# Last feed-forward: routing masks from 32 rows of the array, and the first quadrant's mask issued beside the second's

### What is the reference?

```python
def _L0_ffn_ref(x, w_router, b_router, w1, b1, w2, b2):
    prob = softmax(xf @ w_router + b_router)
    _, idx = jax.lax.top_k(prob, TOP_K)                # 4 of 16 blocks
    mask = (idx[:, :, None] == jnp.arange(N_BLOCKS)).any(axis=1)
    h = relu(jnp.einsum('nd,ebd->neb', xf, w1b) + b1b[None])
    y = jnp.einsum('neb,ebd,ne->nd', h, w2b, mask) + b2
```

### What does the change do?

The choice of each half of the tokens is laid out twice in `left_outT`: group g in the 16 rows from 32g and again in those from 32(g + 2). A mask reads 32 rows of it, and not all 128: the first quadrant's from row 0, the second's from row 64, the other two from row 32. The first quadrant's mask is issued behind products 6 and 3, directly ahead of the second's, and the count that releases the first quadrant's sum goes with it.

```diff
--- before.py
+++ after.py
@@ -1429,9 +1429,12 @@
 
         def product_count(q, which):
 
+            moe = plan[q // 2][1]
             if q % 2 == 0:
-                return 7 * q + ((1, 5, 2, 6, 3, 7).index(which) + 1 if which != 4 else 11)
-            return 7 * (q - 1) + (1, 5, 2, 6, 0, 3, 7, 4).index(which) + 7
+                order = (1, 5, 2, 6, 3, 7) if moe else (1, 5, 6, 2, 3, 7)
+                return 7 * q + (order.index(which) + 1 if which != 4 else 11 if moe else 10)
+            order = (1, 5, 2, 6, 0, 3, 7, 4) if moe else (1, 5, 6, 0, 2, 3, 7, 4)
+            return 7 * (q - 1) + order.index(which) + 7
 
         def copy_count(q, which):
             return 3 * q + ((1, 5, 6).index(which) + 1)
@@ -1552,9 +1555,10 @@
                                         first and c == 0, last and c == 1, not first)
                 return mm
 
-            def mask(bank, half, g, sub, f, first):
-                at = BLOCKS * (2 * half + g) + FC * (sub - MOE_SUBS) + f
-                return pe.matmul(bank[:], shut[:, at:at + 1].to_broadcast([P, P]), left_outT[half][:], start=first, stop=True, skip_group_check=bank is not ps_2)
+            def mask(bank, half, g, sub, f, first, again=0):
+                at = BLOCKS * (g + 2 * again) + FC * (sub - MOE_SUBS) + f
+                rows = slice(SEQ * (g + 2 * again), SEQ * (g + 2 * again + 1))
+                return pe.matmul(bank[:], shut[rows, at:at + 1].to_broadcast([SEQ, P]), left_outT[half][rows, :], start=first, stop=True, skip_group_check=bank is not ps_2)
 
             def operand(n, i, o):
                 if n and opens[n] and not i:
@@ -1594,12 +1598,8 @@
                     if q:
                         pe.wait_ge(s["added"], add_count(q - 1, 11 if moe else 22))
                     mm = product(q, ps_2, A12, B21, True, moe)
-                    if not moe:
-                        if not i and opens[n]:
-                            pe.wait_ge(s["shut_done"], 1)
-                            pe.wait_ge(s["leftT_done"], 2 * half + 2)
-                        mm = mask(ps_2, half, 0, sub, 2 * i, False)
-                    mm.then_inc(s["product_done"], 1)
+                    if moe:
+                        mm.then_inc(s["product_done"], 1)
                     operand(n, i, S2)
                     pe.wait_ge(s["copied"], copy_count(q, 1))
                     product(q, chain_bank(q), S2, T2, False, True).then_inc(s["product_done"], 1)
@@ -1610,7 +1610,11 @@
                     pe.wait_ge(s["copied"], copy_count(q, 5))
                     mm = product(q, ps_5, S4, B22, False, moe)
                     if not moe:
-                        mm = mask(ps_5, half, 0, sub, 2 * i + 1, False)
+                        if not i and opens[n]:
+                            pe.wait_ge(s["shut_done"], 1)
+                            pe.wait_ge(s["leftT_done"], 2 * half + 2)
+                        mask(ps_2, half, 0, sub, 2 * i, False).then_inc(s["product_done"], 1)
+                        mm = mask(ps_5, half, 0, sub, 2 * i + 1, False, 1)
                     mm.then_inc(s["product_done"], 1)
                     operand(n, i, S3)
                     pe.wait_ge(s["copied"], copy_count(q, 6))
@@ -1735,9 +1739,10 @@
                 act.activation(z, z, ACT.Exp).then_inc(s["exp_done"], 1)
 
             def left_transposed(half, g):
-                at = SEQ * (2 * half + g)
                 act.wait_ge(s["left_ps"], 2 * half + g + 1)
-                act.activation(left_outT[half][at:at + BLOCKS, :], ps_lead[0:BLOCKS, :], copy).then_inc(s["leftT_done"], 1)
+                for at in (SEQ * g, SEQ * (g + 2)):
+                    a = act.activation(left_outT[half][at:at + BLOCKS, :], ps_lead[0:BLOCKS, :], copy)
+                a.then_inc(s["leftT_done"], 1)
 
             def step(n):
                 p, moe, half, sub = plan[n]
```

### Where does the old version spend its time?

How to read it: one execution, slowest core, us unless ns; L and a number is a source line. 1 busy time by engine, 2 the same in 40 slices (tenths; PEclk the granted TensorE clock), 3 DMA queues, 4 the chain that set the end, 5 groups by cost and what they waited for, 6 DMA issues and landing times.

```text
span 2409.1 us, 34574 instructions
## 1 busy us (share of the span) xinstructions
PE 2327.9 (97%) x13200; PEld 1906.0 (79%) x13216; DVE 1628.5 (68%) x2627; ACT 1134.6 (47%) x1702; POOL 3.7 (0%) x5
## 2 busy tenths in 40 slices
PE   5999969999989999999999999999999999999999
PEld 3667668998977888888888888888888888777777
DVE  6766667787787657566675786575666657867763
ACT  3433354455465545463535454453535445554552
POOL 0000000000000000000000000000000000000000
PEclk8999989999999999999999999999999999999999
DMA  9766420000012211111111111111111111111211
GB/s 367 292 255 275 184 78 10 10 10 19 28 65 84 66 54 58 52 61 59 44 62 49 62 49 62 44 57 44 53 57 44 62 49 62 49 36 62 79 38 41
DMA packets 49392, 188.46 MB, mean 78 GB/s; under 512 B 7136, under 2 KB 7648, under 8 KB 45152
## 3 DMA queue, kind: packets, MB, share of 16 engines
q1 hardware_dynamic: 49248, 186.46, 21.9%
HBM read 178.05 MB, written 8.39 MB: 77 GB/s over the span
## 4 chain that ended last, share of the span: by engine, by line
PE 67%; DVE 2%; ACT 0%; issue 0%; ACTq 0%; DVEq 0%
PE ff_ps_down L83 12%; PE ff_ps_down L85 12%; PE ff_ps_down L84 12%; PE ff_ps_up L83 10%; PE ff_ps_up L85 10%; PE ff_ps_up L84 10%; PE ff_ps_lead L1520 0%; PE ff_ps_up L1557 0%; DVE ff_stats L1896 0%; PE ff_ps_lead L1528 0%; PE ff_ps_lead L1536 0%; DVE x_res L2050 0%; DVE ff_up_lo L1885 0%; ACT ff_stage L1782 0%; DVE x_res L2057 0%
## 5 line engine op out<-in xcount | busy, mean ns | idle before, releaser
L83 PE MATMUL ff_ps_up<-r_hi,ff_up_hi 128*128 128x512 f32 x1120 | 449.4, 401 | 6.5 <-ACT ff_stage L1762 4.3
L85 PE MATMUL ff_ps_up<-r_hi,ff_up_lo 128*128 128x512 f32 x1120 | 438.1, 391 | 0.0
L84 PE MATMUL ff_ps_up<-r_lo,ff_up_hi 128*128 128x512 f32 x1120 | 437.8, 391 | 0.0
L83 PE MATMUL ff_ps_down<-ff_down_hi,ff_hid_hi 128*128 128x512 f32 x864 | 339.4, 393 | 0.0
L85 PE MATMUL ff_ps_down<-ff_down_hi,ff_hid_lo 128*128 128x512 f32 x864 | 336.5, 389 | 0.0
L84 PE MATMUL ff_ps_down<-ff_down_lo,ff_hid_hi 128*128 128x512 f32 x864 | 336.2, 389 | 0.0
L2057 DVE SCALAR_TENSOR_TENSOR x_res<-ff_ps_down,moe_share,x_res 128x512 f32<-128x512 f32 x256 | 191.8, 749 | 184.9 <-PE ff_ps_down L85 183.2
L2038 DVE TENSOR_TENSOR ff_hid_lo<-ff_stage,ff_hid_hi 128x512 fp32r<-128x512 f32 x320 | 220.6, 689 | 138.2 <-ACT ff_stage L1782 135.7
L83 PEld LDWEIGHTS ff_ps_up<-r_hi,ff_up_hi 128*128 128x128 f32 x1120 | 211.8, 189 | 51.6 <-ACT ff_stage L1762 5.9
L85 PEld LDWEIGHTS ff_ps_up<-r_hi,ff_up_lo 128*128 128x128 f32 x1120 | 211.2, 189 | 45.0
L84 PEld LDWEIGHTS ff_ps_up<-r_lo,ff_up_hi 128*128 128x128 f32 x1120 | 211.4, 189 | 42.5
(11 more groups left out here) (298 smaller groups left out, 4154.6 us busy)
## 6 DMA issues: line engine op xcount, KB each, us to landing
passing<-up_w SPq DMA_DIRECT2D x80, 512.0 KB, 3.4
passing<-down_w SPq DMA_DIRECT2D x80, 512.0 KB, 3.4
xa_ctxT<-ctxT SPq DMA_DIRECT2D x16, 2056.0 KB, 8.2
passing<-ctxN SPq DMA_DIRECT2D x8, 2048.0 KB, 13.3
xa_ctxN<-ctxN SPq DMA_DIRECT2D x8, 2048.0 KB, 13.4
passing<-attn_w SPq DMA_DIRECT2D x5, 1024.0 KB, 5.7
x_res<-x SPq DMA_DIRECT2D x4, 1024.0 KB, 11.6
xa_ctxR<-ctxR SPq DMA_DIRECT2D x64, 64.0 KB, 11.3
```

The source lines that it names most:

```text
L83: pe.matmul(out, w_hi, m_hi, start=first, stop=False, skip_group_check=resumed)
L84: pe.matmul(out, w_hi, m_lo, start=False, stop=False, skip_group_check=resumed)
L85: return pe.matmul(out, w_lo, m_hi, start=False, stop=last, skip_group_check=resumed)
```

### How long did it take before?

| what | value |
|---|---|
| time, median of 3 runs | 2411.76 us (2411.08 to 2412.23) |
| the profiled execution: time, span | 2410.84 us, 2409.1 us |
| TensorE (PE) busy | 2327.9 us, 97% of the span |
| VectorE (DVE) busy | 1628.5 us, 68% |
| ScalarE (ACT) busy | 1134.6 us, 47% |
| the last layer's masks (L1557) | 64, from 2055.8 us to 2385.7 us |
| TensorE busy from 2200 to 2300 us | 99.42 of 100 us, granted clock 1.00 |

### What did the forecast say?

TensorE was taken to bound the kernel where the change acts. Over 8 steps, 2.8 us idle plus 0.6 us in even pairs make 27 us; less 3.7 us for overlapping masks, 23 us more: 2435 us, range 2428 to 2441.

### Faster or slower?

The kernel now needs 1.8% more time.

The changed kernel takes 2453.96 us (2450.67 to 2458.08, 4 runs) against 2411.88 us: ratio 1.0175, 95% interval 1.0161 to 1.0189. It is 42 us slower; 2435 us, with a range of 2428 to 2441, was forecast. Its profiled execution took 2455.71 us with a span of 2453.8 us, 44.7 us over the span before.

What follows compares the result with a forecast made beforehand.

Steps and rivals of the forecast that it cites:

- The direction: Whole kernel: slower, by 23 us; chance of slower by over 0.2% put at 0.94.
- the main cause: Odd pairs, last layer: ScalarE's copy releasing product 7 stands behind the late first sum; TensorE idles 2.8 us a step.
- Even pairs: Each even pair's sum starts about 3 us later, delaying the next pair's third product and first copy; 0.6 us a step.
- The step that failed first: Masks on TensorE: each takes one 0.23 us slot; 16 pairs in different rows may overlap, gaining 3.7 us.
- The step that was missing: TensorE's idle in odd pairs was charged 2.8 us a step; the prediction had no term for the clock.
- The alternative: Strongest case against: ScalarE's copy not held by the sum, nothing waits, only 3.7 us gained, 2408 us; no separate chance given.

### Why the prediction missed: half of the loss was foreseen

The changed kernel takes 2454 us where 2412 was the time before, and 2435 (2428 to 2441) was forecast. The direction and the main cause were right; one term of the sum had the wrong sign and one was missing.

**The main cause, foreseen and of the right size.** It is the order of ScalarE's queue in each odd pair of blocks. TensorE makes seven products for a pair. VectorE's sum for the first quadrant now waits for masks that stand directly ahead of the product numbered 7; ScalarE makes the first hidden quadrant of that sum (one of four results of the pair), and only then the copy of product 6 that product 7 needs. Forecast were 2.8 us of idle TensorE a step, measured 2.7 us (3.02 us from masks to product 7), 8 times, 21.6 us. (The forecast's terms for this chain add up to 3.08 us, not to the 3.05 it gives, before the 0.23 us of the masks come off; at its precision that changes nothing.) With only this order changed and the masks left at 128 rows the kernel took 2446.2 us, 34.5 of the 42 us. With only the copy put ahead of the hidden quadrant the changed kernel fell from 2454 to 2434.3 us.

**Even pairs, foreseen and oversized.** The late sum of each even pair was to cost an estimated 0.6 us a step ahead of the next pair's products. Measured were 2.9 us in all, 0.36 a step, in waits for the copy of the next pair's product 1. This and the idle's 0.1 us a step were forecast 2.7 us too dear, which hid as much of the two misses below.

**The step that failed first: that a 32-row mask takes one slot and a pair of them saves one.** The forecast had a mask (the one matmul that shuts the blocks a token left out) take one slot of 0.23 us, a pair in different rows save a slot, and the other masks gain and lose nothing. That was a gain of 3.7 us. The pair did overlap: both masks start together, and with both in the same rows it took 0.21 us more. The Trainium skill (TensorE: Matmul & The Clock Gate, Part 3: Packing small matmuls) says that matmuls at different row positions overlap; the trace agrees. But one mask of 32 rows between products of 128 rows takes 0.52 us and not 0.23. Two that overlap thus cost 0.52 us against 0.46 for two wide ones one behind the other, and the other two masks of each pair of blocks lose 0.29 us each: 10.1 us lost where 3.7 us were to be won. With only the masks narrowed, in the old order, the kernel took 2430.6 us, 18.9 us more, or 0.3 us for each of 64 masks. This term alone is off by 13.8 us. The Trainium skill (TensorEngine Tiling (Array Packing), Key Properties) says that a change of the tiling mode drains TensorE; the traces agree in that the extra falls on entering and leaving, and not on a second 32-row mask behind the first.

**The step that was missing: the clock.** The sum charged the gaps their length alone. Behind five of the eight gaps the granted clock was 0.50, four times for 3.4 us and once for 6.8. The other terms leave 8.3 us for this, and the distances of the matmuls in these stretches give about 8.7. It is the idle time and not the narrow masks: the clock fell in the run with 128-row masks and the gaps, and stayed at 1.00 in the three runs with 32-row masks and no such gap.

**The alternative.** It was said that, if the copy were not held by that sum, only the gain of 3.7 us would be left, 2408 us. With the copy put ahead of the hidden quadrant, 2434.3 us were measured: 10.1 us for the masks, 7.4 us at the next wait, the fourth product's, since the late sum delays VectorE's last one too, and 4.3 us in waits for the copy of product 1. So something still waited. The forecast overlooked the fourth product's wait, and so did the 2422 to 2425 us expected of that run.

### What carries over to other kernels?

Before a releasing count is moved to a later instruction, follow each engine's queue behind the one who waits for it: whatever stands there in order, even if it needs nothing of the moved work, is late as well, and here TensorE stood idle for 2.7 us, 8 times, for a copy of 0.57 us that only stood in line. A narrow matmul between wide ones is to be priced by the distance of the wide neighbours, 0.52 against 0.23 us here. Two that overlapped did not earn that back (0.52 against 0.46 us); three or more in a row were not measured. Short idles of a busy TensorE are to be priced with the clock behind them: here five of eight idles of 2.6 us cost another 1.3 to 2.8 us each.

### What did the runs show of the hardware that was not expected?

- A 32x512 bf16 matmul between 128-row matmuls lengthens their distance by 0.52 us, a 128x512 one by 0.23 us; the mask's own weight load was no longer (0.09 against 0.10 us), but the next product's load started 0.32 us after it and not 0.01.
- Two of them in different rows start together and cost 0.52 us in all; in the same rows 0.72 us.
- Idles of 2.4 to 2.6 us in an otherwise full TensorE were followed by a granted clock of 0.50 in five of eight cases, in the profile of the changed kernel and in that of the run with 128-row masks. The changed kernel's four times spread over 7.4 us, those of before over 1.2 us. Its mean granted clock was 0.987 in the fastest execution and 0.984 or 0.985 in the others, which would fit a number of falls that differs; that is not shown, as the trace is of one execution. Waits of 0.6 to 1.1 us, in the run with the copy ahead, brought no such fall.
